# Expert scores computed inside the attention block instead of after it

## The diff under test

The scores block is gone. `scores_at(u, r)` places its steps for batches 0, 1 and 2 at units 526, 550 and 574 of the attention block, and for batch 3 at unit 616, after its `finish`; the steps of one batch lie 0 to 21 units behind that. They use one set of norm buffers and the free parts of the first pass's buffers `e` and `lg`. The second pass's key loads are issued apart from its query loads, the even group's at unit 60 of each side of 64. In the mixture block the attention's first two loads are issued over six steps, one of their three parts in each. `m4` is loaded at the program's start, and the weights of the balanced experts on the assignment block's SyncE queue, where the last batch's records were stored before.

```diff
         sp.wait_ge(split.sem, 1)
         sp.dma_start(dram.rearrange("a p n -> p a n"), parts[:, :, :]).then_inc(done.sem, 16)
 
-    def load(self, sp, c):
+    def load(self, sp, c, parts=(0, 1, 2)):
         b, pair = divmod(c, HEADS // PAIR)
         side, at = divmod(pair * PAIR, SIDE)
         heads = slice(at, at + PAIR)
-        for a in range(PARTS):
+        for a in parts:
             rows = slice(a * PARTS * HEAD, (a + 1) * PARTS * HEAD)
             sp.dma_start(self.q_ring[rows, c % 2, :, :].rearrange("r h n -> r (h n)"),
                          query_part(self.spill_q[b], a, side, heads)).then_inc(self.stacked[c % 2].sem, 16)
@@ -711,8 +711,8 @@
                         if b == LAST and j == 13:
                             sp.wait_ge(sa.q_spilled.sem, 16)
                             sp.wait_ge(sa.k_spilled.sem, 16)
-                            sa.load(sp, 0)
-                            sa.load(sp, 1)
+                        if b == LAST and 14 <= j < 14 + 2 * PARTS:
+                            sa.load(sp, (j - 14) // PARTS, [(j - 14) % PARTS])
                         if j == 0:
                             sp.wait_ge(spilled.sem, 16 * (b + 1))
                         if k >= RING:
...
@@ -1111,7 +1112,9 @@
 FIRST2 = SIDE_UNITS + 22
 GROUP_UNITS = UNITS1 // GROUPS
 AHEAD = 2
-END = FIRST2 + ALL1 + 20
+SCORES_FROM, SCORES_STEP = ALL1 + 14, 24
+LAST_SCORES = FIRST2 + ALL1 + 18
+END = LAST_SCORES + SCORES_STEP
 
 
 def unit1(u):
@@ -1156,6 +1159,14 @@
     return g // GROUPS if g is not None and g % GROUPS == GROUPS - 1 else None
 
 
+def scores_at(u, r):
+
+    for b in range(BATCH):
+        if u - r == (SCORES_FROM + SCORES_STEP * b if b + 1 < BATCH else LAST_SCORES):
+            return b
+    return None
+
+
 def query_part(spill, a, side, heads):
 
     part = spill[a:a + 1].rearrange("c (s d h) n -> c s d h n", s=2, d=HEAD)[:, side, :, heads, :]
...
@@ -1231,6 +1242,10 @@
         s2_mm, exp2_ready, pv_mm = sig("sa_s2"), sig("sa_e2"), sig("sa_pv")
         acc_copied, acc_t, att_ready = sig("sa_acc_c"), sig("sa_acc_t"), sig("sa_attr")
         att_t, att_copied, o_mm, x_ready = sig("sa_att_t"), sig("sa_att_c"), sig("sa_o"), sig("sa_xr")
+        n_t, n_ready, score_mm, score_ready, scored = (sig(f"sc_{n}") for n in ("nt", "nr", "mm", "sr", "st"))
+        feats, norms = (e[:, 0, :], e[:, 3, :]), (e[:, 1, :], e[:, 4, :])
+        n_cm, score_sb = e[:, 2, :], lg[0:E1, 0, :]
...
@@ -1247,16 +1262,24 @@
                     yield "unit", u + AHEAD
                 found = (("wide", side_at(u, WIDE_AT)), ("shift", side_at(u, SHIFT_AT)), ("a", batch_at(u, A_AT)),
                          ("q", batch_at(u, Q_AT)), ("k", batch_at(u, K_AT)), ("v", batch_at(u, V_AT)),
-                         ("turn", group_at(u, TURN_AT)), ("att", done_at(u, ATT_AT)), ("proj", done_at(u, PROJ_AT)))
+                         ("turn", group_at(u, TURN_AT)), ("att", done_at(u, ATT_AT)), ("proj", done_at(u, PROJ_AT)),
+                         ("norm", scores_at(u, 15)), ("score", scores_at(u, 18)))
                 yield from ((what, n) for what, n in found if n is not None)
...
@@ -1272,18 +1295,26 @@
                     sp.wait_ge(s_mm.sem, CHUNK * (c - 1))
                     sa.load(sp, c)
 
-                def load2(g):
+                def heads_from(g):
                     b, k = divmod(g, GROUPS)
                     side, at = divmod(k * GROUP, SIDE)
-                    heads = slice(at, at + GROUP)
+                    return b, side, slice(at, at + GROUP)
+
+                def load_keys(g):
+                    b, side, heads = heads_from(g)
                     if g >= 2:
                         sp.wait_ge(s2_mm.sem, (g - 1) * GROUP_PIECES)
                     for a in range(PARTS):
                         rows = slice(a * PARTS * HEAD, (a + 1) * PARTS * HEAD)
+                        sp.dma_start(k2_ring[rows, g % 2, :, :].rearrange("r h n -> r (h n)"),
+                                     key_parts(spill_k[b], side, heads)).then_inc(stacked2[g % 2].sem, 16)
+
+                def load2(g):
+                    b, side, heads = heads_from(g)
+                    for a in range(PARTS):
+                        rows = slice(a * PARTS * HEAD, (a + 1) * PARTS * HEAD)
                         sp.dma_start(q2_ring[rows, g % 2, :, :].rearrange("r h n -> r (h n)"),
                                      query_part(spill_q2[b], a, side, heads)).then_inc(stacked2[g % 2].sem, 16)
-                        sp.dma_start(k2_ring[rows, g % 2, :, :].rearrange("r h n -> r (h n)"),
-                                     key_parts(spill_k[b], side, heads)).then_inc(stacked2[g % 2].sem, 16)
                     sp.dma_start(q2_ring[STACK:ROWS2, g % 2, :, :], spill_shift[g // 2][:, heads, :]
                                  ).then_inc(stacked2[g % 2].sem, 16)
 
@@ -1312,15 +1343,28 @@
                     if (k := side_at(u, 10)) is not None:
                         spill_second(k)
                         load2(2 * k)
+                    if u % SIDE_UNITS == 60 and u // SIDE_UNITS < SIDES:
+                        load_keys(2 * (u // SIDE_UNITS))
                     if (k := side_at(u, 27)) is not None:
+                        load_keys(2 * k + 1)
                         load2(2 * k + 1)
                     if (b := batch_at(u, 92)) is not None:
                         spill_first("q", b, q_split, q_parts, spill_q, q_spilled)
                     if (b := batch_at(u, 97)) is not None:
                         spill_first("k", b, k_split, k_parts, spill_k, k_spilled)
+                    if (b := scores_at(u, 14)) is not None:
+                        sp.wait_ge(ln.scaled.sem, normed_turn(b) + 1)
+                        some = slice(b * TILES, (b + 1) * TILES)
+                        for k, rows in enumerate((tiles_of(norms[b % 2]), x[:, some, :], tiles_of(feats[b % 2]))):
+                            sp.dma_start(records_v[:, some, k, :], rows).then_inc(kept[b % 2], 16)
+                    if (b := scores_at(u, 21)) is not None:
+                        sp.wait_ge(score_ready.sem, b + 1)
+                        sp.dma_start(scores[:, b * SEQ:(b + 1) * SEQ], score_sb).then_inc(scored.sem, 16)
+                sp.wait_ge(scored.sem, 16 * BATCH)
 
             @block.gpsimd
             def _(pool):
+                pool.wait_ge(mask_ready.sem, 2)
                 nc.gpsimd.memset(k2_ring[64:ROWS2, :, :, :], 1.0).then_inc(ready.sem, 1)
 
             @block.tensor
@@ -1384,6 +1428,22 @@
                         last = nc.tensor.transpose(out[0:PARTS * SIDE, t * P:(t + 1) * P],
                                                    shift_tm[:, t, :, :].rearrange("p a h -> p (a h)"), ident_b[:, :])
                     last.then_inc(shift_t.sem, 1)
+
+                def turn_normed(b):
+                    pe.wait_ge(ln.scaled.sem, normed_turn(b) + 1)
+                    out = tiles_of(take_slot("norm", b))
+                    for t in range(TILES):
+                        last = nc.tensor.transpose(out[:, t, :], tiles_of(norms[b % 2])[:, t, :], ident)
+                    last.then_inc(n_t.sem, 1)
+
+                def score_experts(b):
+                    pe.wait_ge(n_ready.sem, b + 1)
+                    out = take_slot("score", b)
+                    for n in range(HALVES):
+                        cols = slice(n * BANK, (n + 1) * BANK)
+                        last = nc.tensor.matmul(out[0:E1, cols], mat(m4, MATS4, "cent1"), n_cm[:, cols],
+                                                start=True, stop=True)
+                    last.then_inc(score_mm.sem, 1)
 
                 def second(m):
                     v, hh = divmod(m, GROUP)
@@ -1468,6 +1528,10 @@
                         turn_attended(b)
                     if (b := done_at(u, PROJ_AT)) is not None:
                         out_project(b)
+                    if (b := scores_at(u, 15)) is not None:
+                        turn_normed(b)
+                    if (b := scores_at(u, 18)) is not None:
+                        score_experts(b)
                     for m in pieces2_at(u):
                         second(m)
                         if m % GROUP == GROUP - 1 and m >= GROUP:
@@ -1516,6 +1580,19 @@
                         act.wait_ge(shift_spilled.sem, 16 * k)
                     nc.scalar.activation(shift_bf[:, :], slot_of("shift", k).bitcast(BF16)[0:PARTS * SIDE, 0:SEQ],
                                          ACT.Copy).then_inc(shift_ready.sem, 1)
+
+                def affine(b):
+                    act.wait_ge(n_t.sem, b + 1)
+                    if b:
+                        act.wait_ge(score_mm.sem, b)
+                    nc.scalar.activation(n_cm, slot_of("norm", b), ACT.Identity, bias=vec(vecs, "ln_b"),
+                                         scale=vec(vecs, "ln_g")).then_inc(n_ready.sem, 1)
+
+                def take_scores(b):
+                    act.wait_ge(score_mm.sem, b + 1)
+                    if b:
```

(141 more changed lines are left out.)

121 lines of the change are left out of this document (removed).

## What the kernel has to compute

```python
x = x + _L1_attn_ref(_layernorm(x, axis=-1), L1_attn_Wq, L1_attn_Wk, L1_attn_Wv, L1_attn_Wo, L1_attn_bo)
x = x + _L1_ffn_ref(_layernorm(x, axis=-1), L1_ffn_centroids, L1_ffn_ln_g, L1_ffn_ln_b, L1_ffn_w1, L1_ffn_b1, L1_ffn_w2, L1_ffn_b2)
...
    norm = layer_norm(feat, ln_g, ln_b)
    scores = jax.lax.stop_gradient(norm @ centroids.T)
    sort_by_expert = balanced_assignment(scores)
    routed = feat[sort_by_expert].reshape(E, C, D)
    h = layer_norm(routed, ln_g, ln_b)
    h = jax.nn.gelu(jnp.einsum('ecd,edf->ecf', h, w1) + b1[:, None, :])
    h = jnp.einsum('ecf,efd->ecd', h, w2) + b2[:, None, :]
    out = routed + h
```

## Where the time went without the edit

| | |
|---|---|
| time, median of 3 (range) | 2288.12 us (2280.01 to 2290.55) |
| the profiled execution's own time | 2285.78 us |
| its span | 2284.0 us |
| busy: PE, DVE, ACT | 1631.6 us (71%), 1486.9 us (65%), 1399.7 us (61%) |
| attention's tail, 1850 to 1940 us: PE, DVE, ACT busy | 64.15, 11.45, 50.06 us |
| scores block's stretch, 1940 to 2000 us: PE, DVE, ACT busy | 23.93, 42.11, 22.26 us |
| weights of the balanced experts | 16 transfers of 256 KB and one of 512 KB |

### One profiled run, no edit

One profiled execution on the slowest core, in us unless ns is written; L12 is line 12 of the kernel. 1 busy time (PEld: TensorE's weight loads), 2 busy tenths in 40 slices (PEclk: granted clock), 3 DMA queues, 4 the chain that ended last, 5 costly groups with the idle time before them and its releaser, 6 DMA issues. The chain is left out here.

```text
span 2284.0 us, 22337 instructions
## 1 busy us (share of the span) xinstructions
PE 1631.6 (71%) x6402; PEld 689.8 (30%) x6402; DVE 1486.9 (65%) x3479; ACT 1399.7 (61%) x2636; POOL 141.9 (6%) x126
## 2 busy tenths in 40 slices
PE   4787899999998544777867788676887768311166
PEld 2443344444443101222223222232222223100144
DVE  6655444545453899877788877888777731769922
ACT  4454443434432697899979999799998956300012
POOL 0000000000000100000000000000000000025365
PEclk9898899999999655666577655676556779655578
DMA  3000155554546101101011010110101010240051
GB/s 139 1 0 0 40 153 148 138 152 133 154 142 157 39 23 46 72 12 71 22 45 65 12 71 22 48 62 12 70 22 47 25 38 14 74 80 0 0 181 50
DMA packets 56667, 147.36 MB, mean 65 GB/s; under 512 B 7760, under 2 KB 22480, under 8 KB 53936
## 3 DMA queue, kind: packets, MB, share of 16 engines
q1 hardware_dynamic: 52320, 136.63, 19.9%
q0 software_dynamic: 3072, 8.39, 1.1%
q10 hardware_dynamic: 1152, 0.92, 0.3%
HBM read 126.38 MB, written 19.53 MB: 64 GB/s over the span
## 5 line engine op out<-in xcount | busy, mean ns | idle before, releaser
L1581 DVE CUSTOM_DVE_ANT_0 sa_lg<-sa_e,sa_lg 128x1024 f32<-128x1024 f32 (+7 forms) x512 | 387.2, 756 | 162.4 <-ACT sa_lg L1495 162.2
L1367 PE MATMUL sa_ps<-sa_space 72*128 72x512 bf16 (+3 forms) x768 | 300.4, 460 | 223.5 <-DVE sa_nmax L1572 202.9
L1485 ACT ACTIVATE sa_e<-sa_e,sa_nmax 128x1024 f32<-128x1024 f32 (+7 forms) x512 | 405.4, 792 | 19.7 <-DVE sa_nmax L1572 19.4
L1495 ACT ACTIVATE sa_lg<-sa_e,sa_sum 128x1024 f32<-128x1024 f32 (+7 forms) x512 | 405.1, 791 | 2.6 <-DVE sa_prod L1581 2.2
L1503 ACT ACTIVATE sa_p<-sa_ps 128x512 f32<-128x512 f32 x576 | 339.5, 607 | 108.6 <-PE sa_ps L1401 55.6
L1572 DVE CUSTOM_DVE_ANT_0 sa_e<-sa_ps,sa_mask 128x1024 f32<-128x1024 f32 (+7 forms) x512 | 385.5, 753 | 22.3 <-PE sa_ps L1367 20.7
L1398 PE MATMUL sa_ps<-sa_q2s,sa_k2s 75*128 75x512 bf16 (+3 forms) x768 | 304.6, 433 | 86.3 <-ACT sa_p L1503 63.4
L974 DVE TENSOR_TENSOR mx_hw<-mx_spread,mx_h 128x512 f32<-128x512 f32 x256 | 176.4, 691 | 240.4 <-PE mx_ps L813 201.0
L875 ACT ACTIVATE mx_h<-mx_ps 128x512 f32<-128x512 f32 (+1 forms) x264 | 157.1, 597 | 285.3 <-PE mx_ps L800 264.7
L813 PE MATMUL mx_ps<-mx_hw,m 128*128 128x512 f32 x512 | 261.6, 598 | 6.3 <-DVE mx_hw L974 6.3
L800 PE MATMUL mx_ps<-mx_f,m 128*128 128x512 f32 x512 | 263.1, 600 | 0.8 <-ACT mx_h L875 0.8
(11 more groups left out here) (335 smaller groups left out, 1845.0 us busy)
## 6 DMA issues: line engine op xcount, KB each, us to landing
mx_spread<-mx_spill SPq DMA_DIRECT2D x256, 256.0 KB, 4.0
sa_space<-sa_spill_q SPq DMA_DIRECT2D x96, 96.0 KB
sa_space<-sa_spill_k SPq DMA_DIRECT2D x96, 96.0 KB
sa_q2s<-sa_spill_q SPq DMA_DIRECT2D x48, 192.0 KB
sa_k2s<-sa_spill_k SPq DMA_DIRECT2D x48, 192.0 KB
m<-m_in SPq DMA_DIRECT2D x1, 4256.0 KB
be_w<-w_in SPq DMA_DIRECT2D x16, 256.0 KB
sa_spill_q<-sa_space SPq DMA_DIRECT2D x4, 768.0 KB, 14.4
```

The lines of the kernel that those rows point to most:

```text
L1367: last = nc.tensor.matmul(out[:, col:col + w], q_ring[:, c % 2, local, i * P:(i + 1) * P], k_ring[:, c % 2, local, col:col + w], start=Tru ...
L1485: nc.scalar.activation(e[:, u % 5, 0:w], e[:, u % 5, 0:w], ACT.Exp, scale=-1.0, bias=nmax[:, b % 2, i, h:h + 1], accum_out=sums[:, b % 2, ...
L1495: nc.scalar.activation(lg[:, u % 2, 0:w], e[:, u % 5, 0:w], ACT.Ln, bias=sums[:, b % 2, i, h:h + 1], scale=INV_EPS).then_inc(log_ready.sem, 1)
L1581: nc.vector.tensor_tensor_reduce(out=lg[:, u % 2, 0:w], in0=e[:, u % 5, 0:w], in1=lg[:, u % 2, 0:w], scale=1.0, scalar=0.0, op0=ALU.mult, ...
```

## Forecast, written ahead of the run

The path was taken as serial (attention's tail, scores block, assignment, experts), with DVE fullest in the scores. -33.4 + 12 - 7 - 4 + 3 = -29 us, from 2288 to 2259 us, between 2240 and 2278 in 8 cases of 10.

## On the chip

Change in run time: -1.7%.

The changed kernel takes 2247.19 us, the median of four runs (2242.66 to 2251.01), against 2285.78 us of the kernel before, measured beside it: 38.6 us less, a ratio of 0.9831 with a 95% interval of 0.9801 to 0.9862.

A forecast was written before the change was run, and what follows sets the result against it.

The forecast's parts named there:

- sign: Whole kernel: faster by over 0.5% at 0.86, within 0.5% at 0.09, slower at 0.05.
- the stated range: Whole kernel: between 2240 and 2278 us in 8 cases of 10, around 2259 us.
- The scores' stage shrinks to one batch: Behind the last batch of x: only batch 3 follows, 18.7 us in place of 52.1, so 33.4 us fall away.
- The chain of two norms: Last batch's scores: two norms of 6.67 us each, part of the 18.7 us left behind x.
- The ending: Last batch's scores: 5.37 us from the end of the norm's scaling to the copied scores.
- The tail grows by the threaded batches: Attention's tail: batches 0 to 2 partly fit ACT's gaps; 4 us of each stay, 12 us in all.
- All three chains exposed: Attention's tail, slower case: lockstep with the norms' handovers exposes 56 us, nothing won in loads, 2314 us; slower given 0.05.
- The tail's stall halves with the keys loaded early: Second pass in the tail: of a 14.95 us stall for loads, about 7 us go.
- The experts gain from weights loaded early: Balanced experts: first rows were waited for 11.40 us; weights loaded in the assignment make it 4 us less.
- Records ahead of the scores and weights beside the key copies: Last scores and assignment: records ahead on one queue and weights sharing engines with key copies cost about 3 us.
- the sum's silence ahead of the tail: Stretches before the attention's tail: the sum of -29 us holds no term for them.

## Afterwards

### Why the prediction was right in sign and in range, and short in size

Forecast were 2259 us, 29 us less than before; measured were 2247.19 us, 38.6 us less. The gain has two causes, each about half of it by whole times. The first is that the scores of three of four batches are computed in the attention's tail (its last stretch, with only the second pass left): with this kept and the repairs named next taken back, the kernel took 2270.87 us, 18.7 us under the kernel before (ratio 0.9930, 0.9906 to 0.9954). The second is three repairs of waits that the change also holds: the attention's first loads spread over six steps of the mixture, GpSimd's fill of the key buffer held back until DVE has written its mask, and the keys of the second pass loaded apart from its queries and ahead of them. These repairs bring the rest, 20 to 24 us: 24 from the two medians of 2270.87 and 2247.19 us, 20 from the two differences to the kernel before. By stretches of the traces the repairs weigh more: 7.6, 4.7, 6.5 and at least 6.4 us for them, and 30.8 less 14.6 to 19.5 us for the threading.

That the time fell into the stated range owes something to luck. Between the two profiled spans, 43.1 us apart, the stretches that the forecast priced won 20.3 us (30.8, 1.0, 0.9 and 0.7 us, less 13.1 by which the tail grew), not 29; 18.8 us came from stretches that it had not priced, and 4.0 us from a first stretch whose work the change leaves alone (265.7 and 261.7 us, put down to chance).

Step by step:

- **The scores' stage shrinks to one batch: forecast 33.4 us, measured 30.8.** From the last batch of `x` to the last copied scores 52.1 us passed before and 21.3 after. The chain of two norms was sized well (13.3 us, measured 13.5). The ending was not (5.4 us, measured 7.7): ACT waited 3.39 us for PE's turns and 3.46 us for its products, 1.07 and 1.97 before. Before, PE had idled 0.98 us when the last turns came, and the granted clock of the ending was 1.00 of full speed, the level of 2.4 GHz; here PE had idled 14.83 us, and over its turns and products the clock averaged 0.53, mostly the level of 1.2 GHz. The eight turns took 1.97 us where they took 1.09 before, and the products 3.37 us in place of 1.88; these 2.4 us are the ending's whole excess.
- **The tail grows by the threaded batches: forecast 12 us, measured 14.6 to 19.5.** With all batches computed behind the tail it lasted 97.7 us; with three threaded in, 112.3 to 117.2; with the keys loaded late it was 104.1 without and 119.5 and 120.9 with them. All three chains exposed, 56 us, which the forecast named as the way to end slower, did not come. The size came from ACT's added work of 5.3 us a batch less what would fit its gaps, and that reasoning did not hold where it was tried: with the six squares moved to DVE, ACT was busy 5.4 us less in the tail and the tail was no shorter (113.4 us). The cost is not ACT's load from the squares; the rest of ACT's added work, PE's turns and products and the handovers around them remain, and their shares were not separated.
- **The tail's stall halves with the keys loaded early: forecast 7 us, measured 6.4 to 7.9.** ACT's wait fell from 14.95 to 7.09 us, and the tail without threaded batches from 104.1 to 97.7 us. With the keys loaded beside the queries again the wait was 14 us.
- **The experts gain from weights loaded early: forecast 4 us, measured 0.7 at most.** The first rows came 2.6 us sooner (8.76 us in place of 11.40), but the stage took 105.6 us against 106.3, and 105.6 to 106.6 in other runs with early weights. PE waits later for ACT, 7.11 and 6.31 us, and ACT itself idled 12.40 and 11.60 us before its work there, past the end of the matmuls that it takes; what holds it was not found. DVE's step that waits for the same matmuls as ACT's first of an expert began 0.04 us before it both times, which points to one event that both waited for. The kernel before had two waits of PE for ACT too, 2.35 and 6.58 us.
- **Records ahead of the scores and weights beside the key copies: forecast a loss of 3 us, measured none.** Scores to DVE's first step took 5.0 us (6.0 before), the assignment 170.9 (171.8). The records are issued 6.7 us before the scores, and the scores did not come later for it.
- **The step that failed is the sum's silence ahead of the tail.** It priced the earlier key loads only in the tail, and the spreading of the mixture's loads and the holding back of GpSimd's fill not at all. Those stretches gave 18.8 us: 7.6 in the mixture, 4.7 at the attention's start, 6.5 in its sides (the stretches of 64 units that follow). Each came back when its edit alone was undone: the mixture at 488.6 us in place of 481.1, a cast of DVE at the attention's start at 4.90 us in place of 0.16, the sides at 981.9 us in place of 976.2. In the kernel's whole time the keys undone cost 6.6 us; of the other two there is one execution each, 2254.94 us with the burst put back and 2247.42 us with the fill not held back, and the second does not stand out from the changed kernel's 2242.66 to 2251.01 us.

Two of these waits could have been read from the kernel before. In its mixture PE is busy 49.78 us or more of each 50 us from 500 to 650 us, and one wait of DVE for the spread weights stands beside the burst of twelve attention loads on the same queue: 12.5 us in which PE idled 6.3 (waited for: us in all, times, longest).

```profile
DVE mx_hw L974 <- DMA mx_spread<-mx_spill: 14.2, 4, 12.5
...
PE mx_ps L813 <- DVE mx_hw L974: 6.3, 1, 6.3
```

The twelve issues take 0.72 us each, and with the burst alone put back the DMA engines were busy one to two tenths at 61 to 94 GB/s for some 8 us, in place of nine tenths just before; whether the slow transfers or the time of the issues cost the stage more was not separated. The Trainium skill, page "DMA: Bandwidth & Descriptors", section "Why a DMA increments its semaphore by 16 and not by 1", says that a transfer is spread over the largest number of engines, up to 16, that divides the outermost sizes of both its patterns. With 24 rows on one side and 3 parts on the other, 3 of 16 engines is an estimate from that page, and the share of one to two tenths agrees with it. In the packet records of that run, three packets were under way at once at most times from 699 to 706.5 us, and 16 or more just before.

At the attention's start a cast of 128x128 on DVE took 4.90 us and ended 0.08 us after GpSimd's fill of 6.92 us; with the fill issued behind it, it took 0.16 us. The two rows of the kernel before:

```profile
758.93 6.92 POOL L1324 MEMSET sa_k2s<- 11x8192 bf16 x1 [509.76 <-POOLq L693]
...
761.03 4.90 DVE L1701 CAST sa_mask<-masks 128x128 f32<-128x128 bf16 x1
```

The Trainium skill, page "SBUF — State Buffer", section "Who interferes with whom", says that GpSimd shares a pair of ports with DVE, that a cast may take it, and that whoever starts first keeps it for its whole instruction. The trace agrees: the fill began first in all three kernels with the long cast, and DVE's own fills beside it were not held up (0.91 and 0.81 us with and without).

### What to carry to other kernels

A change that moves work also moves and holds back transfers, and each such edit has a stretch of its own; price them one by one, by the wait that ends there, even where they lie far from what the change is named for. A stage that runs alone can shrink to its last piece when the other pieces are threaded into an earlier loop, but the loop pays for it: here about 17 of 31 us were given back, and taking the squares off ACT returned nothing that could be measured. On a queue that feeds a stage without slack, a burst of narrow transfers for the next stage holds up the stage's own, here by 6 to 8 us; spread over its steps, the same transfers did not.

### What the runs showed of the hardware that was not expected

- A cast of 128x128 on DVE stretched from 0.16 to 4.90 us while GpSimd filled 11x8192 elements of bf16 elsewhere, in three of three profiles in which the fill began first, and in none of five in which it began after the cast.
- Loads of 96 KB on 24 rows cost SP 0.72 us each to issue and kept the DMA engines at one to two tenths of their time; twelve of them ahead of the mixture's own loads cost it 6 to 8 us (487.4 to 488.7 us with the burst, 480.3 to 481.1 without).
- In the balanced experts of the changed kernel ACT idled 12.40 and 11.60 us and went on 5.1 and 4.3 us after the matmuls that it takes had ended by the trace (whose ends of matmuls are modelled), with no releaser named, and DVE, which waited for the same products, went on within 0.04 us of it; the kernel before has one such wait, of 11.86 us. The cause is open.
